# Two value projections moved ahead of the scores, an even pace of maxima tiles, and the first key remainder on GpSimd

### What is the reference?

```python
x = layernorm(x + linear_attention(x))          # elu+1 feature maps
# cross attention, 16 heads of 16 features, 512 queries and 512 keys
q = split_heads(x @ Wq.T + bq)
k = split_heads(ctx @ Wk.T + bk)
v = split_heads(ctx @ Wv.T + bv)
attn = softmax(q @ k^T / sqrt(16), axis=-1)
x = layernorm(x + merge_heads(attn @ v) @ Wo.T + bo)
x = layernorm(x + ffn(x))                       # 4 gated experts with LoRA, hidden size 1024
```

### Which lines change?

Four things are moved. The number of maxima tiles in a pair is two everywhere, where the first four pairs had three; the rows of group 7 go behind pair 26 instead of 25. Value projections 0 and 1 are issued in the front, in place of four warming matmuls and ahead of the first maxima tile; the four projections share two banks and are copied two at a time. The order of the first ten maxima tiles, head picks and query projections is new, with the transposes of the rows of group 0 directly behind tile 9, and ScalarE copies the picks ahead of the second query chunk and the rows ahead of `q2`. The remainder of the first key chunk (`kf`) is computed by ScalarE and GpSimd instead of VectorE, and its lowest part by VectorE instead of GpSimd.

```diff
-MAX_STEP = (3,) * 4 + (2,) * 28
-LAST_ROWS = 25
+MAX_STEP = (2,) * 32
+LAST_ROWS = 26
...
+        V_BANK = (2, OB)
...
@@ gpsimd
-            pool.wait_ge(kmid_ready, 1)
-            nc.gpsimd.tensor_tensor(k_part[2][:, 0, :], kf[:, 0, :], k_part[1][:, 0, :], ALU.subtract).then_inc(klo_ready, 1)
+            pool.wait_ge(k2_ready, 1)
+            nc.gpsimd.tensor_tensor(kf[:, 0, :], kf[:, 0, :], k_part[0][:, 0, :], ALU.subtract).then_inc(kr_ready, 1)
...
+            V_bias(0)
+            V_bias(1)
+
             c = C - 1
...
-            V_bias(0)
             split_max(1)
-            for kt in range(1, KT):
-                V_bias(kt)
+            V_bias(2)
+            V_bias(3)
             split_max(2)
@@ scalar
             K_high(0)
+            nc.scalar.activation(kf[:, 0, :], ps[:, K_BANK[0], :], ACT.Identity, bias=b_k2[:, 0:1]).then_inc(k2_ready, 1)
             act.wait_ge(kr_ready, 1)
...
-            pick_copy(0)
-            pick_copy(1)
+            def V_copy(m):
+                act.wait_ge(V_done, 2 * m + 2)
+                copy(V[:, 2 * m:2 * m + 2, :, 0:DH],
+                     ps[:, V_BANK[m], :].rearrange("p (k h d) -> p k h d", k=2, d=DH)).then_inc(V_taken, 1)
+
+            for m in range(GH):
+                pick_copy(m)
+            V_copy(0)
             Q_high(1, OB, slice(0, T), 3)
+            rows_copy(0)
             nc.scalar.activation(q2[:, 1, :], ps[:, OB, :], ACT.Identity, bias=b_q2[:, 1:2]).then_inc(q2_ready, 1)
-            pick_copy(2)
-            pick_copy(3)
-            rows_copy(0)
             for p in range(PAIRS):
...
-                if p < KT:
-                    act.wait_ge(V_done, p + 1)
-                    copy(V[:, p, :, 0:DH], ps[:, OB, 0:D].rearrange("p (h d) -> p h d", d=DH)).then_inc(V_taken, 1)
+                if p == 1:
+                    V_copy(1)
@@ vector
-            K_rest(0)
             dve.wait_ge(xb_ready, 1)
...
+            dve.wait_ge(kmid_ready, 1)
+            nc.vector.tensor_tensor(k_part[2][:, 0, :], kf[:, 0, :], k_part[1][:, 0, :], ALU.subtract).then_inc(klo_ready, 1)
             dve.wait_ge(rstd_ready[0], 2)
@@ tensor
-            keep_warm(3, 4)
+            pe.wait_ge(w_v2_in, 16)
+            pe.wait_ge(res_1, 2)
+            project_V(0)
...
             pick_halves(1, 0)
+            project_V(1)
             maxima(0, 1)
...
             maxima(2, 4)
-            pe.wait_ge(pick_ready, 1)
+            pick_head(2)
+            maxima(4, 6)
+            pick_head(3)
+            maxima(6, 7)
             project_half(OB, w_q2, x1T, chunk(1), 0, Q_done)
-            maxima(4, 6)
+            maxima(7, 9)
             project_half(OB, w_q2, x1T, chunk(1), 1, Q_done)
-            maxima(6, 8)
-            pick_head(2)
-            keep_warm(2, 1)
-            maxima(8, 9)
             max_scores(9)
-            pick_head(3)
-            keep_warm(2, 2)
             max_rows(0)
...
-                    pe.wait_ge(w_v2_in, 16)
                     pe.wait_ge(q2_ready, 1)
-                if p < KT:
-                    project_V(p)
+                if p < 2:
+                    project_V(2 + p)
                 elif p < VALUES_LAG:
-                    if p == KT:
-                        pe.wait_ge(V_taken, KT)
-                    keep_warm(OB, 2)
+                    if p == 3:
+                        pe.wait_ge(V_taken, 2)
+                    if p >= 3:
+                        keep_warm(OB, 1)
```

More of the change, by code:

```diff
@@ L259, in decoder_layer @@
         V_done, V_taken, V_ready = sem("V_done"), sem("V_taken"), sem("V_ready")
+        k2_ready = sem("k2_ready")
         K_done, khi_ready = sem("K_done"), sem("khi_ready")
@@ L500, in _, with V_bias @@
             add_bias(x1b, x1, bo2_row, x1b_ready)
+            def V_bias(kt):
+                pool.wait_ge(V_taken, kt // 2 + 1)
+                values = V[:, kt, :, 0:DH]
+                nc.gpsimd.tensor_tensor(values, values, bv_row.rearrange("p (h d) -> p h d", d=DH), ALU.add)\
+                    .then_inc(V_ready, 1)
+            V_bias(0)
+            V_bias(1)
             c = C - 1
@@ L1110, in project_V @@
             def project_V(kt):
-                if kt:
-                    pe.wait_ge(V_taken, kt)
+                bank, at = V_BANK[kt // 2], kt % 2 * D
                 for c in range(C):
-                    last = nc.tensor.matmul(ps[:, OB, 0:D], ctxT[:, c, chunk(kt)],
+                    last = nc.tensor.matmul(ps[:, bank, at:at + D], ctxT[:, c, chunk(kt)],
                                             w_v2[:, c, :], start=(c == 0), stop=(c == C - 1))
```

### What did one profiled run look like?

How to read it: one execution, slowest core, us unless ns; L and a number is a source line. 1 busy time by engine, 2 the same in 40 slices (tenths; PEclk the granted TensorE clock), 3 DMA queues, 4 the chain that set the end, 5 groups by cost and what they waited for, 6 DMA issues and landing times.

```text
span 145.3 us, 2164 instructions; the slowest of 8 cores (143.0 to 145.3 us)
## 1 busy us (share of the span) xinstructions
PE 130.8 (90%) x748; PEld 70.8 (49%) x748; DVE 99.3 (68%) x228; ACT 72.5 (50%) x105; POOL 64.7 (45%) x103
## 2 busy tenths in 40 slices
PE   6599999988988999999999999999979989999900
PEld 2034486655434564232333323324739964799900
DVE  2003766976996978779897984493561848999882
ACT  3016604174166778786868787672154016663030
POOL 6899950544734636154851600000047000999230
PEclk9959999999999999999999999999999999999985
DMA  4799600133223322691000000000000000000003
GB/s 117 206 274 283 180 0 0 51 100 108 103 99 107 106 95 56 170 373 37 0 5 0 0 0 0 0 5 0 0 0 5 2 0 0 0 0 5 0 0 144
DMA packets 8968, 9.55 MB, mean 66 GB/s; under 512 B 2237, under 2 KB 7613, under 8 KB 8958
## 3 DMA queue, kind: packets, MB, share of 16 engines
q1 hardware_dynamic: 8526, 9.09, 20.2%
q10 hardware_dynamic: 432, 0.33, 1.1%
HBM read 5.94 MB, written 0.52 MB: 45 GB/s over the span
## 4 chain that ended last, share of the span: by engine, by line
PE 71%; DVE 14%; ACT 4%; DMA 4%; issue 2%; POOL 2%; POOLq 1%; ACTq 0%; DVEq 0%
PE ps L1216 10%; PE ps L1177 10%; PE ps L1204 9%; PE ps L1347 8%; PE ps L1369 7%; DMA w_dq<-in_attn_Wdq 4%; PE ps L1187 3%; PE ps L1033 3%; DVE stats L732 3%; PE ps L1114 3%; PE ps L1027 2%; PE ps L1240 2%; PE ps L1359 2%; ACT QS L592 1%; PE ps L1071 1%
## 5 line engine op out<-in xcount | busy, mean ns | idle before, releaser
L820 DVE TENSOR_REDUCE nm<-ps 128x1 f32<-128x512 f32 x64 | 41.1, 687 | 7.8 <-PE ps L1177 7.8
L668 ACT ACTIVATE prob<-ps 128x1024 f32<-128x1024 f32 x32 | 32.1, 1023 | 10.9 <-PE ps L1204 10.8
L1177 PE MATMUL ps<-KS,QS 96*128 96x512 bf16 x64 | 21.5, 381 | 1.3 <-ACT QS L592 1.2
L1204 PE MATMUL ps<-QS,KS 99*128 99x512 bf16 x64 | 18.8, 380 | 0.7 <-ACT QS L592 0.7
L570 POOL TENSOR_TENSOR hid_part<-prob,hid_part 128x512 fp32r<-128x512 f32 x7 | 11.9, 1733 | 11.5 <-ACT hid_part L592 11.5
L1216 PE MATMUL ps<-prob,V 128*32 128x512 f32 x128 | 16.8, 604 | 0.0
L465 POOL TENSOR_TENSOR rstd<-vareps,half 128x2 f32<-128x2 f32 x4 | 2.8, 696 | 26.2 <-DVE vareps L738 26.1
L1177 PEld LDWEIGHTS ps<-KS,QS 96*128 96x128 bf16 x64 | 6.0, 96 | 16.7 <-DVE nm L820 10.4
L1369 PE MATMUL ps<-w_out_part,hid_part 128*128 128x256 f32 x96 | 12.5, 289 | 0.0
L1347 PE MATMUL ps<-x2T_part,w_i_part 128*128 128x256 f32 (+1 forms) x72 | 12.5, 327 | 0.0
L1369 PEld LDWEIGHTS ps<-w_out_part,hid_part 128*128 128x128 f32 x96 | 12.0, 189 | 0.3
(11 more groups left out here) (192 smaller groups left out, 217.7 us busy)
## 6 DMA issues: line engine op xcount, KB each, us to landing
KS<-k_part SPq DMA_DIRECT2D x24, 64.0 KB, 2.6
QS<-q_part SPq DMA_DIRECT2D x18, 64.0 KB, 2.6
w_i<-in_ffn_WiT SPq DMA_DIRECT2D x1, 1024.0 KB, 6.4
w_out<-in_ffn_WoT SPq DMA_DIRECT2D x1, 1024.0 KB, 8.9
xT<-in_xT SPq DMA_DIRECT2D x2, 256.0 KB, 4.7
ctxT<-in_ctxT SPq DMA_DIRECT2D x1, 512.0 KB, 8.0
x<-in_x SPq DMA_DIRECT2D x1, 512.0 KB, 11.4
out<-x SPq DMA_DIRECT2D x2, 256.0 KB, 2.1
```

What stands on the lines that cost most here:

```text
L668: nc.scalar.activation(prob[:, u % PROBS, 2 * i:2 * i + 2, :], ps[:, SC[p % 2]:SC[p % 2] + 2, :], ACT.Exp, scale=SCALE).then_inc(exp_done, 1)
L820: nc.vector.reduce_max(nm[:, g % 2, t, j:j + 1], ps[:, RING_BANK["max", n], :], AX_X, negate=True)\
L1177: nc.tensor.matmul(ps[:, bank, :], QS[0:ROWS, slot(g, j), chunk(t)], KS[0:ROWS, slot(g, j), :], start=True, stop=True).then_inc(mx_done, 1)
L1204: last = nc.tensor.matmul(ps[:, SC[p % 2] + a, :], KS[0:MROWS, head, chunk(kt)], QS[0:MROWS, head, :], start=True, stop=True)
```

### How fast was the old version?

| what | value |
|---|---|
| time, median of 3 runs | 149.44 us (148.1 to 150.07) |
| time of the profiled execution | 147.25 us |
| its span, slowest core | 145.3 us (cores 143.0 to 145.3) |
| TensorE (PE) busy | 130.8 us, 90% |
| VectorE (DVE) busy | 99.3 us, 68% |
| ScalarE (ACT) busy | 72.5 us, 50% |
| GpSimd (POOL) busy | 64.7 us, 45% |
| 76.69 to 83.01 us (about four pairs) | PE 6.32, DVE 5.17, ACT 5.01 us busy; granted clock 1.00 |
| shares of the chain that ended last | PE 71%, DVE 14%, ACT 4%, DMA 4% |

### What was predicted before the run?

TensorE's matmuls, in their order of work, were taken to set the pace from first scores to last maxima. 149.4 - 2.6 gained + 8.3 added = 155.1 us, with some hidden 154.6 us, range 151.8 to 157.2.

### What happened to the run time?

Run time went up by 4.3%.

The changed kernel takes 154.32 us (median of 4 runs, 153.29 to 155.88) against 149.47 us for the kernel before. The ratio is 1.0426, with a 95% interval of 1.0315 to 1.0537: slower. Single cores of a chip can be held back by several microseconds in an execution; the ratios here leave such executions out.

The account below looks back on a forecast made before the run.

Parts of the forecast that it names:

- TensorE, in its fixed order, stands idle at each of groups 1 to 6 until ScalarE has copied the rows: Between row transposes and scores of pair 4k: TensorE waits for exponential, 1.02 us copy and issue; about 1.3 us, 7.8 together.
- behind the last maxima tile 0.5 us more: At the end of the maxima: one pair of scores and values covers VectorE's three reduces less well, 0.5 us added.
- the cause is where the row transposes stand, at the end of the pair ahead of the scores: Tile 8k+11, with group k's row transposes behind it, moves from pair 4k-3 to the end of 4k-1, exposing the 1.02 us copy.
- two value projections and a warming matmul fewer in the pairs gain 1.9 us: In the loop of pairs: two projections leave, 1.7 us gained, and one warming matmul fewer, 0.2 us gained.
- the scores start 0.7 us sooner: Before the first scores: row transposes start about 1.1 us earlier; second value projection and VectorE's key remainder cost 0.4 together.
- 155.1 us by the sum, 154.6 after some hiding: Whole kernel: 149.4 less 2.6 gained plus 8.3 added gives 155.1 us; some hides in first pairs' ring-buffer waits, so 154.6.
- The strongest way to the other side: Wait for rows mostly covered by VectorE and ScalarE running behind TensorE; only 2.6 us gain left, 147.5 us; no separate chance.

### Why was the prediction right, and where a step of it was off?

The main cause of the slowdown is the even pace of two maxima tiles a pair (maxima tiles are the score matmuls whose row maxima VectorE takes). It takes four tiles, two pairs, from the head start that the row maxima have over the scores that need them. With the pace and the place of the last rows alone changed in the kernel before, the stretch from the first scores to the last products with the values grew from 52.33 to 59.45 us on all eight cores, and the shortest execution took 153.29 us beside 147.84 us. With one of the two lost pairs of head start given back to the changed kernel (three tiles in the first two pairs), its ratio to the kernel before fell from 1.043 to 1.0015.

Point by point:

- **Forecast: TensorE, in its fixed order, stands idle at each of groups 1 to 6 until ScalarE has copied the rows; 1.3 us each, 7.8 us in all.** Right in kind, somewhat large. TensorE waited 6.7 us in seven waits for the copied rows, of which 0.31 us at the very first scores; the other six are 6.4 us, 1.1 us each. At group 4 the transposes of an output block stood in the gap, which the forecast had not counted, and only 0.51 us were left; at the other five it was 1.11 to 1.25 us, a little under the 1.3.
- **Forecast: behind the last maxima tile 0.5 us more.** The wait of the last transposes for VectorE's split rose from 0.2 to 0.7 us, so this held.
- **Forecast: the cause is where the row transposes stand, at the end of the pair ahead of the scores.** This was the incomplete step. With only the transposes moved one pair earlier, the waits for the copy vanished, but waits of 2.2 us for GpSimd's split and 2.0 us for VectorE's reduces took their place, and the ratio only went from 1.043 (1.032 to 1.054) to 1.033 (1.021 to 1.045). What has become too short is the distance from the last maxima *tile* of a group to its scores, which has to hold reduce, split, transposes and copy. That the transposes stand last is where the lack shows.
- **Forecast: two value projections and a warming matmul fewer in the pairs gain 1.9 us.** Close: with the new pace in both, the stretch from the first scores to the last products is 59.45 us without and 57.74 us with the rest of the change, 1.7 us less.
- **Forecast: the scores start 0.7 us sooner (1.1 for the rows sent off at once, less 0.4 for the projection and the key remainder).** Wrong. From VectorE's first residual addition to the first scores it took 19.18 us instead of 19.04. The shortened way from split to scores came as forecast, 45.77 - 43.82 = 1.95 us instead of 45.12 - 42.19 = 2.93. But the end of the split came 1.1 us later, not 0.4. Of that, 0.30 us is the value projection ahead of the first maxima tile, as forecast. 0.44 us is GpSimd's power function ahead of the second half of x1, which took 1.14 instead of 0.70 us with VectorE's new key subtraction beside it (that step was put at 0.1 us), and 0.41 us, which the forecast did not have, is VectorE's cast of the maxima, 0.58 instead of 0.17 us with GpSimd's value bias beside it. With only that bias moved behind the split, the way from the addition to the first scores was 0.41 us shorter.
- **Forecast: 155.1 us by the sum, 154.6 after some hiding; measured 154.32.** That it came so close is in part luck, because two misses partly cancelled: the idle time was 1.4 us smaller and the start of the scores 0.8 us later than forecast. The 0.5 us taken off the sum for hiding in ring-buffer waits came from no row, and no such hiding is seen; the two stretches together grew by 0.14 + 5.41 = 5.55 us, beside 5.7 us in the sum. The strongest way to the other side, that the wait for the rows would be covered by other engines' lag, did not come about: in the changed kernel ScalarE's exponentials waited 17.3 us for TensorE's scores and VectorE's reduces 14.1 us for its maxima tiles, so over the whole stretch neither was behind (page of the profile after; the last figures are busy us, mean ns, and us waited):

```profile
L829 DVE TENSOR_REDUCE nm<-ps 128x1 f32<-128x512 f32 x64 | 40.7, 685 | 14.1 <-PE ps L1187 14.1
L677 ACT ACTIVATE prob<-ps 128x1024 f32<-128x1024 f32 x32 | 31.9, 1022 | 17.6 <-PE ps L1214 17.3
```

In the kernel before, the power function (chain) and the cast (timeline) were these:

```profile
30.06 0.70 POOL rstd L487
...
41.40 0.17 DVE L833 CAST nm_part<-nm 128x8 bf16<-128x8 f32 x1
```

These rows show what the two slow instructions ran beside (timeline of the changed kernel: the power function on POOL for the first half of x1, then for the second half, then the cast):

```profile
28.53 0.69 DVE L810 TENSOR_TENSOR x<-ps,x 128x512 f32<-128x512 f32 x1
28.63 0.70 POOL L467 TENSOR_TENSOR rstd<-vareps,half 128x2 f32<-128x2 f32 x1 [1.00 <-DVE vareps L746]
...
30.46 0.69 DVE L815 TENSOR_TENSOR k_part<-kf,k_part 128x512 bf16<-128x512 f32 x1
30.57 1.14 POOL L489 TENSOR_TENSOR rstd<-vareps,half 128x2 f32<-128x2 f32 x1 [0.89 <-DVE vareps L746]
...
41.76 1.41 POOL L506 TENSOR_TENSOR V<-V,rows 128x256 f32<-128x256 f32 x2 [1.87 <-ACT V L596]
...
42.63 0.58 DVE L842 CAST nm_part<-nm 128x8 bf16<-128x8 f32 x1
```

VectorE's subtraction, on two operands in SBUF, ended at 30.46 + 0.69 = 31.15, and the power function ended 0.56 us after that. GpSimd's two additions ended at 41.76 + 1.41 = 43.17, and the cast, begun at 42.63, ended at 43.21. In both pairs the one that began second was the one that grew. The same power function beside VectorE's residual addition (28.53), which has only one of its two inputs in SBUF, kept its 0.70 us. The Trainium skill, "SBUF — State Buffer", section "Who interferes with whom", says that VectorE and GpSimd share one pair of SBUF ports under an exclusive lock, that casts of VectorE can need it and hold off whoever comes second for the whole instruction, and that a VectorE instruction with two inputs in SBUF contends with a GpSimd instruction that reads SBUF, while one with a single SBUF input, outside the modes that use both ports, does not. The trace agrees with that, and the run with the bias moved agrees for the cast; for the power function no run took the subtraction away.

### What carries over to other kernels?

When work runs ahead of its user through a pipeline of several engines, count its head start from the *first* step (here the maxima tile) to the use, and hold it against the sum of all steps between. Spreading the early work evenly looks harmless, since no engine has more to do, but it spends exactly this head start; and moving a middle step only moves the wait. Small operations on VectorE that gate TensorE are best kept clear of GpSimd's large tensor operations.

### What did the runs show of the hardware?

- The cost of a 128x8 cast on VectorE more than tripled, from 0.17 to 0.58 us, by a neighbour on GpSimd; a power function on 128x2 elements on GpSimd went from 0.70 to 1.14 us beside a subtraction on VectorE with both inputs in SBUF, and stayed at 0.70 us beside an addition with one of them in PSUM.
- A load can reach TensorE by a long way. With the old pace in the changed kernel, SyncE's queue waited 1.7 and 0.6 us for key parts that now come later, the load of feed-forward weights went out later, GpSimd's cast waited 7.77 us for it, and the split behind that cast held TensorE's transposes for 4.0 us on one core and not at all on another. Behind those 4.0 us TensorE's granted clock was 0.57 for four microseconds, and 1.00 on the core without the wait. A wait on a DMA in the middle of an engine's list makes everything that stands behind it there as uncertain as the DMA.
- TensorE's clock can fall for a moment without a stall that explains it. With one pair of head start given back to the changed kernel, core 7 was granted half the clock for two microseconds early in the pairs (columns: stretch, its length, busy time of PE, PEld, DVE, ACT and POOL, granted clock, DMA share, GB/s):

```profile
45.00:48.00 3.00, 2.42 (x15) 1.33 (x16) 2.60 (x5) 2.18 (x3) 0.36 (x1) 0.93 0.33 103
48.00:50.00 2.00, 2.00 (x6) 1.25 (x5) 1.04 (x2) 0.55 (x1) 1.86 (x3) 0.50 0.37 116
```

A clock of 0.50 is the level of 1.2 GHz. Ahead of it TensorE had waited 0.80, 0.18 and 0.30 us, but core 4, which kept its clock through that stretch, has waits of the same sizes. From the first scores to the last products core 7 took 99.73 - 46.90 = 52.83 us against 51.16 on core 4. Core 0 lost its clock at the same place (0.57 from 46 to 50 us), and so did two cores in the run with only the transposes moved, while all cores of the kernels before and after kept 1.00 there. What sets off the fall on one core and not on another stays open.
